# A four-layer gated attention stack: hand-overs to the feed-forward parts reordered, keys read in two parts

## The diff under test

At the ends of attentions 0 to 2, VectorE's statistics of the first six tiles come ahead of the wait for the last group of row sums, and the normalisation of these tiles comes behind the last residual and the statistics of the last two tiles. At the hand-overs to the second and third feed-forward part two unread products stand ahead of both transposes instead of six between them and two behind them, and the products of a token half wait for that half of `XT` only. In the third part the loop over the token halves is the outer one, and the down products of the first four tiles wait for three of the six `HU` blocks. The context of layer 3 is fetched as soon as the last value products of attention 2 are done (before: once the statistics of its last tiles are), and its normalisation is put between the second and the third gate multiplication. The keys are read back in two parts, the second behind the read of the second batch's queries.

```diff
@@ sync: keys and queries
             def read_keys(a):
-                read(a, lambda e: KS[64 * e:64 * e + 48, :, :], S, TOK, s_kw, 96 * (a + 1), s_ks)
+                read(a, lambda e: KS[64 * e:64 * e + 48, :, :], S, 2 * S, s_kw, 96 * (a + 1), s_ks)
 
             def queries(a):
                 for k, (t0, t1) in enumerate(LATER):
                     write(3 + a, QP, ((0, 3, 5), (1, 4), (2,)), t0, t1, s_qp, 3 * (len(LATER) * a + k), s_qw[k])
                     read(3 + a, lambda e: QS[64 * e:64 * e + 48, e::2, :], t0, t1, s_qw[k], 96 * (a + 1), s_qs[k])
+                    if k == 0:
+                        read(a, lambda e: KS[64 * e:64 * e + 48, :, :], 2 * S, TOK, s_kw, 96 * (a + 1), s_kr)
...
-            sp.wait_ge(s_var, 12)
+            sp.wait_ge(s_fa, PV_AT[2] + UNITS // 4)
             sp.dma_start(CX, ctx_in).then_inc(s_ldcx, 16)
@@ scalar: third feed-forward part
-            for h in range(3):
-                for c in range(NC):
+            for c in range(NC):
+                for h in range(3):
                     nc.scalar.activation(SG[:, h, half(c)], ra.take(act)[:, :], ACT.Silu).then_inc(s_ea, 1)
@@ tensor: attention
                         if t == 16:
                             pe.wait_ge(s_ks, 32 * (a + 1))
+                        if t == 32:
+                            pe.wait_ge(s_kr, 32 * (a + 1))
@@ tensor: second feed-forward part
+            rehearse(2)
             turn(XN, 0, 4)
-            rehearse(6)
             turn(XN, 4, NT)
-            rehearse(2)
-            pe.wait_ge(s_ea, ra.n)
+            at = ra.n
             for c in range(NC):
+                pe.wait_ge(s_ea, at - 1 + c)
                 product(ra, [(w("wr1"), XT[:, half(c)])], s_fa)
@@ tensor: third feed-forward part
+            rehearse(2)
             turn(XN, 0, 4)
-            rehearse(6)
             turn(XN, 4, NT)
-            rehearse(2)
-            pe.wait_ge(s_ea, ra.n)
+            at = ra.n
             pe.wait_ge(s_win, 1)
-            for h in range(3):
-                for c in range(NC):
+            for c in range(NC):
+                pe.wait_ge(s_ea, at - 1 + c)
+                for h in range(3):
                     product(ra, [(WINF[:, 0, h * P:(h + 1) * P], XT[:, half(c)])], s_fa)
                     product(rd, [(WINF[:, 1, h * P:(h + 1) * P], XT[:, half(c)])], s_fd)
-            pe.wait_ge(s_ed, rd.n)
+            at = rd.n
             for t in range(NT):
+                pe.wait_ge(s_ed, at if t >= 4 else at - 3)
                 product(rb, [(HU[:, h, t * P:(t + 1) * P], WINF[:, 2, h * P:(h + 1) * P]) for h in range(3)], s_fb)
@@ vector: attention
+                        if G == LG - 1:
+                            statistics(X, 0, FAST)
                         src = lb.take(dve)
                         dst = OTN
                         if G >= LG - 4:
                             dst = OTNL
                         if G == LG - 1:
-                            statistics(X, 0, FAST)
                             src = bank[1]
                             dve.wait_ge(s_ea, PV_AT[a] + LG)
...
                     if t == UNITS + PV_T - 2:
-                        normalise(X, XN, 0, FAST)
                         lb.take(dve)
...
                 statistics(X, FAST, NT)
+                normalise(X, XN, 0, FAST)
                 normalise(X, XN, FAST, NT)
@@ vector: third feed-forward part
             dve.wait_ge(s_ldcx, 16)
-            layernorm(CX, CX)
-            for h in range(3):
-                for c in range(NC):
-                    k = h * NC + c
+            statistics(CX, 0, NT)
+            for c in range(NC):
+                for h in range(3):
+                    k = c * 3 + h
+                    if k == 2:
+                        normalise(CX, CX, 0, NT)
                     src = rd.take(dve)
```

More of the change, by code:

```diff
@@ L352, in program @@
         s_qp = sem("s_qp")
-        s_kw, s_ks = sem("s_kw"), sem("s_ks")
+        s_kw, s_ks, s_kr = sem("s_kw"), sem("s_ks"), sem("s_kr")
         s_qw = [sem(f"s_qw{k}") for k in range(len(LATER))]
```

## What the kernel has to compute

```python
for i in range(4):
    x = x + tanh(g_xattn[i]) * attention_i(layernorm(x), ctx)
    x = x + tanh(g_ffn[i]) * ffn_i(layernorm(x))

# attention 0 to 2, per batch and head (bias and mask differ per layer)
scores = q @ k.T / sqrt(8) + bias
out = softmax(masked(scores)) @ v      # then @ Wo.T + bo

# attention 3: keys and values from both inputs
kv = concatenate([layernorm(ctx), layernorm(x)], -2) @ Wkv

# feed-forward 2 (the third)
gate, up = x @ wg.T, x @ wu.T          # 128 -> 384, weights int / 127
h = silu(gate) * up
return h @ wd.T
```

## The kernel as it stood

| what | before |
|---|---|
| median of three runs | 780.25 us |
| lowest to highest | 774.64 to 782.35 us |
| the profiled execution's own time | 776.54 us |
| its span | 774.8 us |
| TensorE (PE) busy | 704.2 us, 91% |
| VectorE (DVE) busy | 551.2 us, 71% |
| ScalarE (ACT) busy | 489.2 us, 63% |
| GpSimd (POOL) busy | 171.7 us, 22% |
| mean granted TensorE clock | 0.974 |
| chain that ended last | PE 65%, DVE 16%, ACT 9%, issue 5%, DMA 3%, POOL 2% |

### Profiler output for the unedited kernel

One profiled execution on the slowest core, in us unless ns is written; L12 is line 12 of the kernel. 1 busy time (PEld: TensorE's weight loads), 2 busy tenths in 40 slices (PEclk: granted clock), 3 DMA queues, 4 the chain that ended last, 5 costly groups with the idle time before them and its releaser, 6 DMA issues.

```text
span 774.8 us, 15068 instructions
## 1 busy us (share of the span) xinstructions
PE 704.2 (91%) x5054; PEld 398.6 (51%) x5054; DVE 551.2 (71%) x1753; ACT 489.2 (63%) x1343; POOL 171.7 (22%) x165
## 2 busy tenths in 40 slices
PE   6988998989998978998799999899989999889997
PEld 3656674557665322333256666554346666554332
DVE  7799998789995378488857999755046656636563
ACT  3788972678992767698658999525666556423211
POOL 7511311651002076256633000201000000000000
PEclk9999998999999989999899999999999999999999
DMA  5695000362000000000007200000000000000000
GB/s 207 126 269 238 3 2 1 91 139 79 3 2 0 1 0 1 0 1 0 1 2 134 52 2 2 15 15 0 0 1 2 1 1 2 1 1 0 1 0 27
DMA packets 17356, 27.59 MB, mean 36 GB/s; under 512 B 1408, under 2 KB 15360, under 8 KB 16640
## 3 DMA queue, kind: packets, MB, share of 16 engines
q1 hardware_dynamic: 17280, 26.64, 13.0%
HBM read 19.03 MB, written 7.60 MB: 34 GB/s over the span
## 4 chain that ended last, share of the span: by engine, by line
PE 65%; DVE 16%; ACT 9%; issue 5%; DMA 3%; POOL 2%; SPq 1%; DVEq 0%; ACTq 0%; POOLq 0%
PE bank L1121 12%; PE bank L1360 7%; DVE RING L1933 4%; PE bank L1224 4%; PE bank L1519 4%; PE bank L1378 4%; PE bank L1211 4%; DVE RING L1945 3%; PE bank L1338 3%; PE bank L1142 2%; PE bank L1506 2%; PE bank L1244 2%; PE bank L1413 2%; PE bank L1313 2%; PE bank L1732 2%
## 5 line engine op out<-in xcount | busy, mean ns | idle before, releaser
L920 ACT ACTIVATE RING<-RING,NMX 128x256 f32<-128x256 f32 x384 | 190.7, 500 | 31.2 <-DVE NMX L1933 29.6
L1933 DVE CUSTOM_DVE_ANT_0 RING<-bank,ADJM 128x256 f32<-128x256 f32 x384 | 144.0, 413 | 17.0 <-PE bank L1313 12.9
L1360 PE MATMUL bank<-W,RING 128*128 128x128 f32 x768 | 118.4, 279 | 13.7 <-ACT RING L932 12.3
L1360 PEld LDWEIGHTS bank<-W,RING 128*128 128x128 f32 x768 | 88.3, 143 | 35.1 <-ACT RING L920 26.2
L1945 DVE COPY RING<-bank 128x512 f32<-128x512 f32 x144 | 98.5, 686 | 4.7 <-PE bank L1360 4.3
L567 POOL TENSOR_TENSOR small<-small 128x2 f32<-128x2 f32 (+2 forms) x17 | 19.3, 1138 | 258.8 <-DVE small L1794 258.8
L920 ACT ACTIVATION_READ_ACCUMULATOR RING<-RING,NMX 128x1 f32 x384 | 72.9, 190 | 0.0
L834 ACT ACTIVATE RING<-bank,NMX 128x512 f32<-128x512 f32 x64 | 43.3, 683 | 42.9 <-DVE NMX L1862 22.9
L1862 DVE TENSOR_REDUCE NMX<-bank 128x1 f32<-128x512 f32 x64 | 39.4, 678 | 32.0 <-PE bank L1211 31.9
L1378 PE MATMUL bank<-RING,ARENA 128*32 128x256 f32 x768 | 61.9, 397 | 0.0
L1519 PE MATMUL bank<-ARENA,W 64*128 64x512 f32 x180 | 58.4, 655 | 2.3 <-DVE ARENA L2160 1.9
(11 more groups left out here) (272 smaller groups left out, 1293.5 us busy)
## 6 DMA issues: line engine op xcount, KB each, us to landing
scratch<-ARENA SPq DMA_DIRECT2D x18, 192.0 KB, 2.7
ARENA<-scratch SPq DMA_DIRECT2D x6, 576.0 KB, 8.4
W<-in_weights SPq DMA_DIRECT2D x1, 2564.0 KB, 22.5
scratch<-ARENA SPq DMA_DIRECT2D x18, 128.0 KB, 2.7
ARENA<-scratch SPq DMA_DIRECT2D x6, 384.0 KB, 5.9
W<-in_weights SPq DMA_DIRECT2D x2, 1024.0 KB, 13.7
W<-in_weights SPq DMA_DIRECT2D x1, 1905.5 KB, 14.8
scratch<-ARENA SPq DMA_DIRECT2D x18, 64.0 KB, 8.3
```

Of the source, the lines that this page charges most:

```text
L920: nc.scalar.activation(P_OF(n)[:, q * S:(q + 1) * S], S_OF(n)[:, q, :], ACT.Exp, bias=NMX[:, 2 * t + q:2 * t + q + 1], scale=-1.0, accum_o ...
L1360: mm = nc.tensor.transpose(bk[:, o:o + P], P_OF(n)[:, i:i + P], ident)
L1933: nc.vector.tensor_tensor_reduce(out=S_OF(n)[:, q, :], in0=SBANK(n)[:, q * S:(q + 1) * S], in1=ADJM[:, b, q, :], scale=-1.0, scalar=BIG, o ...
```

## Forecast, written ahead of the run

The prediction put the hand-overs, where TensorE waits for VectorE and runs unread products, on the chain that ends last. Terms 6.9 + 6.9 + 0.8 + 1.6 + 1 - 2 = 15.2 us took 780.25 to about 765.0 us, range 758 to 772.

## Timing with the edit

Faster: a run takes 2.7% less time than it did.

The changed kernel takes 757.69 us (median of four runs, 756.04 to 761.44); the kernel before took 781.3 us beside it. The ratio is 0.973, 95% interval 0.969 to 0.978: 2.7% faster, 20.8 us of 780. The two profiled executions have spans of 774.8 and 755.4 us, 19.4 us apart, with mean granted clocks of 0.974 and 0.982.

The account below looks back on a forecast made before the run.

Parts of the forecast that it names:

- The two hand-overs, 6.9 us each: Attention to second and third feed-forward part: fewer unread products and earlier last tiles start the products 6.9 us sooner each.
- Order by token half, 0.8 us: Third feed-forward part: the order removes the wait for the last HU (0.70 us of VectorE and its hand-overs), gaining 0.8 us.
- The clock, 2 us against: Behind the hand-overs' idle stretch: the low clock may fall on real products, up to 1.7 us each; 2 us loss in all.
- The strongest case for a slower kernel: Behind a hand-over: clock stays low through some 30 us of real products, costing 30 against 17, about 793 us; slower 0.02.
- fits into VectorE's slack: Third part's gate products: the context's statistics fit into VectorE's slack among them; no term in the sum.
- Keys in two parts, 1 us: Score matmuls waiting for DMA: splitting the keys' read can gain at most the 2.5 us wait; 1 us taken.
- The first attention's end, 1.6 us: End of the first attention: the change gains 1.6 us there.

## Looking back

### Why the prediction was right in direction and too small in size

The forecast was 765.0 us, 15.2 us less than before; measured were 757.69 us, 20.8 us less by the ratio of 0.973. The median lies 0.3 us below the forecast range of 758 to 772 us; by the ratio, 780.25 us would become 759.4 us, just inside it.

**The main cause.** TensorE's way from the attention into the next feed-forward part became shorter, because six of eight unread products are gone from it (products whose result nobody reads), and VectorE adds the residual of the last two tiles ahead of the normalisation of the other six. From the last row sums to the first product it takes 9.3 and 7.4 us at the two hand-overs, before 16.1 and 14.2; with the third part's products that makes 14.4 of the 19.4 us between the two traces. Fewer unread products, VectorE's new order at the attention's end and, by the chain of waits, the early fetch of the next context share in it, and the first gives little without the other two. With the unread products put back into the changed kernel the time is 771.65 us (ratio 0.990). With VectorE's old order put back into it, it is 765.52 us (0.984). With the unread products changed alone in the old kernel the gain can't be told from none (777.31 us, 0.997), and with them and VectorE's order together it is half of the whole (767.83 us, 0.987). The early fetch was never changed alone: that it is the third part rests on that last trace, in which TensorE stood 2.88 us for the context's normalisation.

**The two hand-overs, 6.9 us each: right.** The prediction summed six of eight unread products gone, the other two moved into an idle stretch, and the last tiles sooner. Measured on the traces: 6.8 us each. The last normalised tile came 1.6 us sooner after the last row sums of attention 2, as forecast.

**Order by token half, 0.8 us: right.** The products of the third part went from 16.8 to 16.0 us, and the wait of 0.70 us for VectorE's last gate product ahead of the down products is gone from the chain.

**The clock, 2 us against: the step that failed.** The prediction took TensorE's idle stretch, and the fall of the clock behind it, to stay as they were, and allowed for the lower clock to fall on real products now. In the trace of the changed kernel the clock did not fall at either hand-over. Before, TensorE stood for 2.63 us ahead of the first transposes; now the residual goes ahead of the normalisation, two unread products fill part of the wait, and 0.75 us are left. Counted over the eight traces: after a gap of 2.63 us the granted clock fell from 1.00 to 0.50 in 6 of 6 hand-overs, after 2.05 us in 2 of 4, after 0.75 us in 0 of 6. At the end of the first attention, where the same two gaps occur (2.65 and 0.75 us), it fell in 2 of 3 and in 0 of 5. The prediction read the order only as earlier tiles; undone, it lengthened the hand-overs and the products behind them by 7.2 us instead of about 3. The strongest case for a slower kernel, a clock low through 30 us of products, didn't come either: without any unread product, in the hand-over where the clock fell, it cost 1.7 us.

The Trainium skill, "TensorE: Matmul & The Clock Gate", Part 1, says that throttled is the default state and activity releases it. By that rule the two unread products that are left aren't waste. The trace of the kernel without any unread product agrees in one of its two hand-overs, where the products behind took 17.7 instead of 16.0 us.

**The context "fits into VectorE's slack": right, but half seen.** It fits because the change fetches it 1.6 us after the last row sums start and normalises it between multiplications. The prediction gave this part no term. With the old late fetch and nearly as short a hand-over (8.3 us) TensorE stood 2.88 us for it, and the third part's products took 21.8 us. The Trainium skill, "DMA: Bandwidth & Descriptors", Rules for kernel authors, advises to issue a DMA early and wait for it late; the trace agrees, with 3.35 us of fetch on the chain where the context is fetched late and none where it is fetched early.

**Keys in two parts, 1 us: not shown.** The stretch that holds the wait shrank by 4.2 us from trace to trace, and the wait of 2.52 us is gone. But with the keys in one piece and all else as changed there is no such wait either (763.44 us, ratio 0.981, its interval overlapping that of the changed kernel). Of the two other kernels with whole keys, the one with only the unread products changed waits 0.5 us, and the one with VectorE's order changed as well not at all. The prediction took a wait of one trace for one of the kernel.

**The first attention's end, 1.6 us: 1.0 came.** The last normalised tile came 1.5 us sooner, but the first queries of attention 1 only 1.0 us: in the trace after, a stretch of lower clock (0.69 over 4 us) lay on the products in between.

**The sum.** The two traces are 19.4 us apart, 4.2 more than forecast. The hand-overs and the third part's products gave 14.4 for 14.6 us, the clock nothing for 2 us against, and the stretch of the first attention's end and attention 1 gave 4.2 for 2.6 us (1.6 and the 1 for the keys). Layer 3 (2.2 us) and the rest (1.4 us the other way) had no term. So 2.0 us of the shortfall are the clock term; the other 2.2 us lie where no run shows that the change did it; as far as is known they are luck.

**What stays open.** Layer 3 was 2.2 us shorter in the trace after, with the same program. Some 1.7 us of that is one stretch of lower clock (0.57 over 4 us) in the trace of before. TensorE stands there for 0.7 to 0.8 and then 1.1 us in all eight traces alike, yet the clock fell in the three traces with the old order of the third part (248.9 to 249.5 us for layer 3) and in none of the five with the new one (247.2 to 247.7 us). No run tells whether that is more than chance. Nor is it settled why the mean clock over the whole span is 0.977 to 0.984 in the changed kernel's four runs and 0.961 to 0.969 without the two unread products. Three kernels with one part taken back were slower than their traces explain where the edit acts: 14.0 us for 10.5 with the unread products back, 9.0 us for 1.7 with none, and 5.8 us for nothing with the keys in one piece. The changed kernel's four runs may have been lucky by some us; from one kernel's median to another's, differences of that size can't be read as the effect of an edit.

### What to carry to other kernels

Removing filler work from the chain gives its full worth only together with what it hides: look behind it for the next chain (here a context fetch and its layer norm) and move that first. Where an engine's wait can't be removed, put the filler into the wait (here it took no time there, and the evidence that it kept the clock is one hand-over of two) and order the feeding engine so that the piece that completes the set goes first, not the largest piece. A wait that shows once in one trace is not yet a property of the kernel.

### What the runs showed of the hardware

The scatter of one kernel goes with its mean granted clock: of the runs of the kernel before on one chip, those at 0.977 and 0.978 took 774.03 and 774.40 us, and those at 0.959 to 0.961 took 783.25 to 786.15 us. The same instructions up to the end of attention 0 took from 112.4 to 118.5 us, the longest with the clock at 0.50 over 12 us. Unread products cost by the clock that they meet: twelve instructions of them took 5.57 us of the chain behind a fall and 3.87 us at the full clock. Two waits of 0.7 to 0.8 and 1.1 us close together in layer 3 had a fall behind them in three of eight traces, so short waits don't rule one out.
